# Splitting the transposed probabilities of two units with one instruction per engine

### Which function is being tuned?

```python
q = rope(rmsnorm(einsum('bsd,ed->bse', x, Wq)))     # 32 query heads of 128
k = rope(rmsnorm(einsum('bsd,ed->bse', x, Wk)))     # 8 key heads
v = einsum('bsd,ed->bse', x, Wv)
k_all = concatenate([k_cache[block_table], k], axis=1)   # 512 cached rows + 32 new
v_all = concatenate([v_cache[block_table], v], axis=1)
scores = einsum('bqhd,bkhd->bhqk', q, k_all) * SCALE     # 4 query heads share a key head
scores = where(valid, scores, -1e30)
probs = softmax(scores, axis=-1)
o = einsum('bhqk,bkhd->bqhd', probs, v_all)
x = x + einsum('bse,de->bsd', o, Wo) ...                 # then the routed layer
```

### What was edited?

The transposed values of a pair are treated as one group of 1152 columns over banks 4, 5 and 6. ACT writes `phi` with one instruction for a pair instead of one of 512 and one of 640 columns, and DVE does likewise with `plo`. Both stand in the program where the first unit's instruction stood; the second one's place is empty. PE reports its transposes (`s_tp`) once for a pair, after those of the second unit, and `s_ph` and `s_pl` count pairs too. The transposes of a pair's first unit wait until the whole `plo` of the pair before is done; before, each unit's waited for that of the same unit in the pair before. The other hunks turn the counts of waits from units into pairs.

```diff
--- before.py
+++ after.py
@@ -340,9 +340,9 @@
 
             return psum[:, 2 * (j % 2):2 * (j % 2) + 2, :].rearrange("p a n -> p (a n)")[:, 0:LK]
 
-        def turned(u):
-
-            return psum[:, 4 + u:6 + u, :].rearrange("p a n -> p (a n)")[:, 0:LC + P * u]
+        def turned():
+
+            return psum[:, 4:7, :].rearrange("p a n -> p (a n)")[:, 0:2 * LC + P]
 
         def by_batch(ap):
 
@@ -649,7 +649,7 @@
 
                 slot = 2 * jj % 8
                 pool.wait_ge(s_pn, 2 * pair + 2)
-                after(pool, s_tp, 2 * pair - 2)
+                after(pool, s_tp, pair - 1)
                 pool.sem_inc(s_seen, 1)
                 pool.tensor_copy(pnew[:, jj % 2, :].rearrange("p (a u s) -> p a u s", a=2, u=2),
                                  prob[:, slot:slot + 2, LC:LK].unsqueeze(1).to_broadcast([P, 2, 2, S])).then_inc(s_pq, 1)
@@ -913,12 +913,11 @@
                 act.activation(prob[:, slot, :], prob[:, slot, :], ACT.Exp, bias=mx[:, slot:slot + 1],
                                scale=-1.0, accum_out=rs[:, slot:slot + 1]).then_inc(s_ex, 1)
 
-            def probs_high(n, k):
-
-                u, half = k % 2, k // 2 % 2
-                act.wait_ge(s_tp, n + 1)
-                after(act, s_pv, n - u - 2)
-                act.activation(phi[:, half, LC * u:LC * u + LC + P * u], turned(u), ACT.Copy).then_inc(s_ph, 1)
+            def probs_high(pair, jj):
+
+                act.wait_ge(s_tp, pair + 1)
+                after(act, s_pv, 2 * pair - 2)
+                act.activation(phi[:, jj % 2, :], turned(), ACT.Copy).then_inc(s_ph, 1)
 
             def store_output(pair, jj):
 
@@ -949,7 +948,8 @@
                 for j in range(8):
                     for u in range(2):
                         n, k = 16 * i + 2 * j + u, 2 * j + u
-                        probs_high(n, k)
+                        if u == 0:
+                            probs_high(8 * i + j, j)
                         if not (isinstance(i, int) and n + 4 >= UNITS):
                             exponentials(n + 4, k + 4)
                     if not (isinstance(i, int) and i == 0 and j == 0):
@@ -1311,12 +1311,12 @@
                 dve.tensor_scalar(mask[:, par, 0:LC], G("iota"), col(intf, 3 * B + b), NEG, ALU.is_ge,
                                   ALU.mult).then_inc(s_msk, 1)
 
-            def masked_scores(n, b, k):
+            def masked_scores(n, b, k, pair=0):
                 slot = k % 8
                 if k % 8 == 0:
                     dve.wait_ge(s_msk, 2 * b + 4)
                 dve.wait_ge(s_sc, n + 1)
-                after(dve, s_tp, n - k % 2 - 6)
+                after(dve, s_tp, n // 2 - 3 if isinstance(n, int) else pair - 3)
                 dve.sem_inc(s_seen, 1)
                 dve.tensor_tensor_reduce(out=prob[:, slot, :], in0=score(k), in1=mask[:, k // 8 % 2, :], scale=nrow[:, k // 8 % 2, group(k):group(k) + 1],
                                         
@@ -1327,11 +1327,9 @@
                 dve.wait_ge(s_ex, n + 1)
                 dve.reciprocal(ri[:, k % 8:k % 8 + 1], rs[:, k % 8:k % 8 + 1]).then_inc(s_rc, 1)
 
-            def probs_low(n, k):
-                u, half = k % 2, k // 2 % 2
-                at = slice(LC * u, LC * u + LC + P * u)
-                dve.wait_ge(s_ph, n + 1)
-                dve.tensor_tensor(plo[:, half, at], turned(u), phi[:, half, at], ALU.subtract).then_inc(s_pl, 1)
+            def probs_low(pair, jj):
+                dve.wait_ge(s_ph, pair + 1)
+                dve.tensor_tensor(plo[:, jj % 2, :], turned(), phi[:, jj % 2, :], ALU.subtract).then_inc(s_pl, 1)
 
             dve.wait_ge(s_pkb, 16)
             dve.wait_ge(s_po, KTILES + QTURNS * QTILES)
@@ -1353,10 +1351,11 @@
                     for u in range(2):
                         n, k = 16 * i + 2 * j + u, 2 * j + u
                         if not (isinstance(i, int) and n + 4 >= UNITS):
-                            masked_scores(n + 4, 2 * i + (k + 4) // 8, k + 4)
+                            masked_scores(n + 4, 2 * i + (k + 4) // 8, k + 4, 8 * i + j + 2)
                         if not (isinstance(i, int) and n + 3 >= UNITS):
                             inverse(n + 3, k + 3)
-                        probs_low(n, k)
+                        if u == 0:
+                            probs_low(8 * i + j, j)
 
             dve_turn(0)
             with dve.Fori(1, 15) as i:
@@ -1687,20 +1686,22 @@
 
                 u, slot = k % 2, k % 8
                 pe.wait_ge(s_pn, n + 1)
-                after(pe, s_pl, n - 1)
+                if u == 0:
+                    after(pe, s_pl, pair)
                 if u == 1:
                     pe.wait_ge(s_pq, pair + 1)
                     pe.transpose(bank(6)[:, 0:P], pnew[:, k // 2 % 2, :], G("ident"))
                 for c in range(BPT):
                     mm = pe.transpose(bank(4 + u)[:, P * c:P * c + P], prob[:, slot, P * c:P * c + P], G("ident"))
-                mm.then_inc(s_tp, 1)
+                if u == 1:
+                    mm.then_inc(s_tp, 1)
 
             def weighted(pair, b, jj):
                 par, half = jj // 4 % 2, jj % 2
                 if jj % 4 == 0:
                     pe.wait_ge(s_v[par], VLOADS * (b // 2 + 1) if isinstance(b, int) else VLOADS // 2 * (b - par) + VLOADS)
-                pe.wait_ge(s_ph, 2 * pair + 2)
-                pe.wait_ge(s_pl, 2 * pair + 2)
+                pe.wait_ge(s_ph, pair + 1)
+                pe.wait_ge(s_pl, pair + 1)
                 after(pe, s_ov, pair)
                 for u in range(2):
                     g, o = HK // 2 * u + jj % 4, bank(7)[:, P * u:P * u + P]
@@ -1736,7 +1737,7 @@
 
 
             pe.wait_ge(s_ov, UPAIRS)
-            pe.wait_ge(s_pl, UNITS)
+            pe.wait_ge(s_pl, UPAIRS)
 
             def turn_tokens(n):
                 pe.wait_ge(s_ht, n + 1)
```

### What did one profiled run look like?

One profiled execution on the slowest core, in us unless ns is written; L12 is line 12 of the kernel. 1 busy time (PEld: TensorE's weight loads), 2 busy tenths in 40 slices (PEclk: granted clock), 3 DMA queues, 4 the chain that ended last, 5 costly groups with the idle time before them and its releaser, 6 DMA issues.

```text
span 1453.3 us, 32905 instructions
## 1 busy us (share of the span) xinstructions
PE 1246.3 (86%) x9582; PEld 801.2 (55%) x9582; DVE 1018.2 (70%) x1872; ACT 725.1 (50%) x1348; POOL 743.7 (51%) x1118
## 2 busy tenths in 40 slices
PE   1773747788899999998899899999999997999995
PEld 0442324244345566666677777777777776444442
DVE  7649687699549799987677777777777775433236
ACT  2235142333344455437677677777777775333123
POOL 4724030355227798877677677777777772000020
PEclk9986758899899999999999999999999999999997
DMA  7100000232775666337677777777676766946001
GB/s 195 39 0 0 0 0 0 70 119 87 233 239 165 175 188 199 112 101 189 187 190 192 193 200 200 191 200 198 187 197 196 198 184 197 316 134 180 1 1 58
DMA packets 152635, 207.53 MB, mean 143 GB/s; under 512 B 16257, under 2 KB 106625, under 8 KB 152322
## 3 DMA queue, kind: packets, MB, share of 16 engines
q1 hardware_dynamic: 133458, 180.86, 44.7%
q10 hardware_dynamic: 19120, 25.96, 5.7%
HBM read 154.33 MB, written 52.43 MB: 142 GB/s over the span
## 4 chain that ended last, share of the span: by engine, by line
PE 42%; SPq 22%; DVE 14%; issue 13%; DMA 3%; ACT 2%; POOL 2%; ACTq 1%; POOLq 1%; DVEq 0%
PE psum L1573 13%; PE psum L1760 12%; SPq L473 11%; SPq L439 6%; SPq L481 3%; PE psum L1681 3%; PE psum L1638 2%; PE psum L1710 2%; DVE cacc L1130 2%; PE psum L1695 2%; PE psum L1459 1%; DMA kring<-k_s 1%; PE psum L1563 1%; PE psum L1478 1%; DVE ab L1232 1%
## 5 line engine op out<-in xcount | busy, mean ns | idle before, releaser
L1321 DVE CUSTOM_DVE_ANT_0 prob<-psum,mask,nrow 128x544 f32<-128x544 f32 x256 | 199.4, 779 | 131.4 <-PE psum L1683 128.0
L645 POOL TENSOR_SCALAR prob<-prob,ri 128x544 f32<-128x544 f32 x256 | 184.8, 722 | 147.1 <-DVE ri L1328 137.9
L1681 PE MATMUL psum<-kring,q 128*128 128x512 f16 x768 | 223.3, 381 | 23.6 <-DMA kring<-k_s 21.4
L921 ACT ACTIVATE phi<-psum 128x512 f16<-128x512 f32 (+1 forms) x256 | 166.3, 650 | 127.8 <-PE psum L1695 127.6
L1573 PE MATMUL psum<-x,w 128*128 128x512 f16 x960 | 227.1, 388 | 1.4 <-DVE vo L1272 1.4
L1710 PE MATMUL psum<-phi,vring 128*128 128x128 f16 x2048 | 206.7, 219 | 15.5 <-DMA vnew<-vn_s 10.0
L1334 DVE TENSOR_TENSOR plo<-psum,phi 128x512 f16<-128x512 f32 (+1 forms) x256 | 193.6, 757 | 13.1 <-ACT phi L921 4.7
L913 ACT ACTIVATE prob<-prob,mx 128x544 f32<-128x544 f32 x256 | 191.7, 749 | 7.6 <-DVE mx L1321 1.1
L610 POOL COPY kring<-KT 128x256 f32 x512 | 189.7, 403 | 11.1 <-issue 3.6
L1710 PE MATMUL psum<-plo,vring 128*128 128x128 f16 x1024 | 184.6, 219 | 0.0
L1710 PEld LDWEIGHTS psum<-phi,vring 128*128 128x128 f16 x2048 | 167.7, 98 | 20.9 <-ACT phi L921 13.4
(11 more groups left out here) (266 smaller groups left out, 2206.6 us busy)
## 6 DMA issues: line engine op xcount, KB each, us to landing
vring<-vc_s SPq DMA_DIRECT2D x512, 128.0 KB, 3.0
q_s<-stage SPq DMA_DIRECT2D x16, 1024.0 KB, 5.7
o_s<-oring SPq DMA_DIRECT2D x32, 512.0 KB, 4.1
q<-q_s SPq DMA_DIRECT2D x31, 512.0 KB, 3.3
oland<-o_s SPq DMA_DIRECT2D x8, 1792.0 KB, 11.9
KT<-in_vc ACTq DMA_DIRECT2D x32, 256.0 KB, 2.9
vc_s<-KT ACTq DMA_DIRECT2D x32, 256.0 KB, 3.2
wland<-in_wqT SPq DMA_DIRECT2D x8, 1024.0 KB, 8.6
```

The costliest lines, as they stand in the source:

```text
L645: pool.tensor_scalar(prob[:, slot, :], prob[:, slot, :], ri[:, slot:slot + 1], PSCALE, ALU.mult, ALU.mult).then_inc(s_pn, 1)
L921: act.activation(phi[:, half, LC * u:LC * u + LC + P * u], turned(u), ACT.Copy).then_inc(s_ph, 1)
L1321: dve.tensor_tensor_reduce(out=prob[:, slot, :], in0=score(k), in1=mask[:, k // 8 % 2, :], scale=nrow[:, k // 8 % 2, group(k):group(k) + 1 ...
L1681: pe.matmul(s[:, 0:LC].rearrange("p (a c) -> p a c", c=S), lhsT=q, rhs=kring16[:, par, 0:NPP, l, S * g:S * g + S], start=m == 0, stop=m == 2)
```

### What were the times without the change?

| what | value |
| --- | --- |
| time, median of 3 runs | 1463.09 us (1462.16 to 1467.06) |
| the profiled execution: time / span | 1455.13 us / 1453.3 us |
| attention | about 650 to 1190 us of the span |
| busy, 700 to 800 us | PE 91.34, DVE 72.13, ACT 70.07, POOL 68.90 us of 100; granted clock 1.00 |
| busy, 1000 to 1100 us | PE 93.89, DVE 75.20, ACT 72.81, POOL 71.65 us of 100; granted clock 1.00 |
| mask of one unit (L1321, DVE) | 779 ns, 256 of them |
| chain of waits, 985 to 1010 us, by line | SPq L473 35.5%, issue 27.5%, SPq L439 25.3%, SPq L481 6.2%; no line of PE, ACT, DVE or POOL |
| PE waits, 700 to 1100 us | for the new keys (`kring<-k_s`) 16.5 us in 23 times, for the new values (`vnew<-vn_s`) 8.2 us in 7 |

### What was predicted before the run?

SP's queue paced the kernel before at 4.26 us a pair; afterwards a 4.85 us ring would. The 0.59 us excess over about 126 pairs adds 74 us to 1463 us, forecast as 1538 us, range 1510 to 1570 us.

### What happened to the run time?

New time over old: 1.0924, so slower.

| | before | after |
| --- | --- | --- |
| time, median | 1465.03 us (4 runs, 1462.16 to 1467.06) | 1599.99 us (4 runs, 1599.48 to 1600.59) |
| ratio | 1 | 1.0924 (95% interval 1.0901 to 1.0947) |
| span of the profiled execution | 1453.3 us | 1598.0 us |
| mean distance between query loads of two batches | (1195.35 - 679.95) / 29 = 17.77 us | (1329.62 - 710.98) / 28 = 22.09 us |
| the same for one pair | 4.44 us | 5.52 us |

A forecast was written before the change was run, and what follows sets the result against it.

The forecast's parts named there:

- That the loads' queue sets the pace before, and the engines have room: Steady attention before the change: SP's queue sets the pace, 4.26 us a pair; ACT and DVE have about a quarter free.
- The excess: Attention after the change: ring of 4.85 us exceeds SP's 4.26 us by 0.59 us, 74 us over about 126 pairs.
- The durations of the single instructions: Splits on ACT and DVE: instructions of 1152 columns take about 1.12 and 1.35 us, against 1.30 and 1.51 us for two.
- The time that fewer instructions save: ACT and DVE: the fixed part of two instructions goes, but none lies on SP's path; nothing added to the forecast time.
- The ring through ACT, DVE's order and PE, 4.85 us: Once a pair: ACT 1.12, DVE 1.35, mask 0.78, scores to next split 1.50, handovers about 0.1 us; 4.85 us in all.
- The step that failed: Ring behind DVE's mask: PE writes the next scores and transposes behind them, 1.50 us from scores' start to split's start.
- That a fall of the clock might add time: PE's matmul part: longer idle times might lower the clock from 1.00, lengthening it; pushes the upper bound, no separate chance.

### Why was the prediction right in its direction and wrong in its size?

**The main cause.** Treating the two units of a pair as one group in PSUM closes a ring: transposes on PE, the split on ACT (`phi`), the remainder on DVE (`plo`), and back to the transposes of the next pair. A turn of it takes 5.51 us, where a pair took 4.44 us on average, and there is one turn for each pair. From the remainder back to PE lead three ways: over the mask, the reciprocal, the normalisation and POOL's copy of the new columns; over the mask and PE's next scores; and over the PSUM banks, which the next transposes may overwrite only when the remainder is taken. Three runs opened one, two and all three of them. With POOL's copy of the new columns issued ahead of the next normalisation the kernel fell from 1600.0 to 1519.4 us. With both splits placed behind the second unit's mask, which puts the mask and the reciprocal ahead of the remainder and so brings the copy early too, it took 1494.5 us, and PE waited for the remainder alone. With the remainder written in two parts as well, so that bank 4 came free after its own 512 columns, it took 1464.7 us, the time of before (1465.0). So the 135 us are 80.6 us of waiting for the copy, 24.9 us for the mask's place and 29.8 us for the banks. These shares hold for this order of removal; no run opened the way over the banks alone.

**That the loads' queue sets the pace before, and the engines have room: right in kind, off in size.** The forecast took 17.04 us for a batch, 4.26 us for a pair, from one distance between two query loads. Over 29 batches the mean was 17.77 us, 4.44 us a pair; other distances in the same trace are 17.45 and over 18 us. The one taken was the shortest, not the typical. The excess was thus overstated by 0.18 us a pair, some 23 us. Nor is the pace the queue's alone: from 700 to 1190 us 62.6% of the chain of waits lies on lines of SP's queue and 10.8% on PE.

**The durations of the single instructions: right.** 1.12 and 1.35 us were forecast for 1152 columns, the page after has 1.130 and 1.358 us. The time that fewer instructions save was taken to shorten nothing, and rightly: with one instruction for `phi`, two for `plo` and both behind the second mask the kernel took just the time of before. But the saving itself, 0.18 and 0.16 us by the forecast's figures, was overstated: the means of single instructions, 1.30 and 1.51 us in sum, count an end that overlaps the next start. Back to back two instructions took 1.19 and 1.42 us, 0.06 us more than one. The Trainium skill says in "Perfetto Trace Analysis", section "Optimizing Scalar/DVE Operations", that the engine-busy overhead of an instruction on PSUM is about 51 ns for ScalarE and about 125 ns for VectorE, and that the profiled latency shows about twice as much, since half of it overlaps with the next instruction. The 60 ns of ACT agree with it, the 60 ns of DVE are half of its figure; the measurement decides.

**The ring through ACT, DVE's order and PE, 4.85 us: right, but not the longest.** The forecast closed the ring over the mask, PE's scores behind it and the transposes behind those. With the copy taken out of the way the turn was 4.88 us: 2.44 us from the split to the mask, 0.84 us to the scores, 1.60 us to the next split. That kernel took 1519.4 us, and (4.88 - 4.44) x 126 = 55 us above 1465 are 1520. The forecast's ring thus describes the kernel with the early copy, and the kernel that was to be forecast has a longer one.

**The step that failed: the ring was followed from the mask only to PE's scores.** The forecast let PE transpose as soon as its scores were done, and gave no time to POOL; it spoke of a ring through four engines and had terms for PE, ACT and DVE only. But the mask releases a second way. Behind it in DVE's order stands the reciprocal of the next pair's first unit, which releases the normalisation on POOL; and behind that, in POOL's order, the copy of the new columns, whose own inputs had been ready for 3.72 us (from 1004.50, the copy at 1008.22). PE's transposes need the copy. In the timeline after this way takes 2.18 us from the mask's start to the weight load behind the copy (1006.38 to 1008.56), while the way over the scores takes 1.55 us in the kernel with the early copy (1004.75 to 1006.30). The missing 0.63 us make 79 us over 126 pairs. Together: 1538 forecast, plus 80 for the copy, less 23 for the base, plus about 2 for the higher base time, come to 1597 us, against 1600 measured. The way over the banks, 4.72 us a turn, was not in the forecast either; it is shorter than the other two and shows only when both are gone.

**That a fall of the clock might add time: not seen.** The granted clock is 1.00, the upper of its two levels (2.4 GHz), in the steady attention before and after, with PE busy for 94 and 82 of 100 us.

The Trainium skill says in "Perfetto Trace Analysis", section "Optimizing Scalar/DVE Operations": "If Scalar/Vector aren't saturated, but are causing bubbles on other engines, breaking up instructions may allow work to be completed sooner." The runs here bear it out: with ACT and DVE busy for 54 and 56 of 100 us, two instructions on each instead of one, at the same place, gave back 59 us (1541.0 us).

### What carries over to other kernels?

Fusing two instructions that stand between a producer and the buffer that it reuses lengthens the latency of that step, and takes away the alternation of two buffers. Here neither ACT nor DVE was the limit, so the fewer instructions bought nothing; no run shows a case in which one was. Before such a change follow every way out of each instruction in the ring, through the program order of all engines, until it comes back to the start: an instruction whose inputs are ready can still be held by what stands ahead of it. And take the pace of a loop from many turns, and a wait from the distance of starts, not from one turn and the idle time shown.

### What did the runs show of the hardware?

Two ACT instructions of 512 and 640 columns from PSUM back to back took 1.19 us against 1.13 us for one of 1152, and two on DVE 1.42 us against 1.36 us, though their single means sum to 1.30 and 1.51 us. An instruction over three banks ran at the rate of those over one and two: from 512 to 640 columns ACT took 104 ns and DVE 131 ns for 128 columns, from 512 to 1152 columns 106 and 133 ns. PE's idle time before the transposes that waited for POOL's copy was shown as 0.46 us, and understated a wait that was worth 0.63 us once removed; the idle time of the weight load ahead of them, 0.75 us, overstated it.
